# Cross attention and a gated feed-forward layer on 8 cores: first units in quarters, and new orders of scores, values, softmax and splits

## The edit

The first four units (keys 0, queries 0, 1, 2) come in quarters by chunk, the fifth (values 0) in halves; x is loaded ahead of the context and the mask behind the quarters. VectorE instead of GpSimd adds up the rotation of queries 5. On TensorE the scores of pair j + 1 come ahead of attention times values of pair j. ScalarE computes the exponentials of a pair in one go, and reads the heads of pair 0 (heads_high) before it copies the second keys across; VectorE masks and normalises a pair ahead of the low parts of the heads before it. The splits are placed anew between them.

```diff
--- before.py
+++ after.py
@@ -42,8 +42,9 @@
 PROJECTIONS = [u for u in UNITS if u[0] != "o"]
 CHUNKS = 4
 
-BY_CHUNKS = 2
-SLICED = {"q": 1, "k": 1, "v": 0, "o": 0}
+BY_CHUNKS = 4
+BY_HALVES = 5
+SLICED = {"q": 3, "k": 1, "v": 0, "o": 0}
 
 
 SPLIT_UNITS = [u for u in UNITS if u[0] in "vo"]
@@ -59,7 +60,7 @@
 
 ROPES = [u for u in UNITS if u[0] in "qk"]
 NTH_ROPE = {u: n for n, u in enumerate(ROPES)}
-TURNED_BY_VECTOR = [("q", 1), ("q", 3), ("q", 7)]
+TURNED_BY_VECTOR = [("q", 1), ("q", 3), ("q", 5), ("q", 7)]
 TURNED_BY_POOL = [u for u in ROPES if u not in TURNED_BY_VECTOR]
 
 
@@ -135,6 +136,7 @@
 
         raw_in = [sem(f"raw_in{i}") for i in range(RAW)]
         chunk_in = [[sem(f"chunk_in{n}_{c}") for c in range(CHUNKS)] for n in range(BY_CHUNKS)]
+        half_in = [sem(f"half_in{i}") for i in range(2)]
         x_in, c_in, mask_in, rope_in = (sem(n) for n in ("x_in", "c_in", "mask_in", "rope_in"))
         u1_in, v1_in, u2_in, v2_in, b1_in, b2_in = (sem(n + "_in") for n in ("u1", "v1", "u2", "v2", "b1", "b2"))
         out_st = sem("out_st")
@@ -170,7 +172,9 @@
 
             if AT[u] < BY_CHUNKS:
                 return chunk_in[AT[u]][c], 16
-            return raw_in[slot(u)], 16 * (AT[u] // RAW + (slot(u) >= BY_CHUNKS))
+            if AT[u] < BY_HALVES:
+                return half_in[c // 2], 16
+            return raw_in[slot(u)], 16 * (AT[u] // RAW + (slot(u) >= BY_HALVES))
 
         def multiplied(u):
 
@@ -221,15 +225,16 @@
 
         @block.sync
         def _(sp):
+            sp.dma_start(x[:], t["x"]).then_inc(x_in, 16)
             sp.dma_start(cf[:], t["ctxT"]).then_inc(c_in, 16)
             for n in range(BY_CHUNKS):
                 u, g = UNITS[n]
                 for c in range(CHUNKS):
                     sp.dma_start(raw[:, n, c], t["w" + u + "_chunks"][g, c]).then_inc(chunk_in[n][c], 16)
-                    if (n, c) == (0, 0):
-                        sp.dma_start(x[:], t["x"]).then_inc(x_in, 16)
             sp.dma_start(mask_raw[:], t["mask"]).then_inc(mask_in, 16)
-            for n in range(BY_CHUNKS, len(UNITS)):
+            for i in range(2):
+                sp.dma_start(raw[:, BY_CHUNKS, 2 * i:2 * i + 2], t["wv"][0, :, 2 * i:2 * i + 2]).then_inc(half_in[i], 16)
+            for n in range(BY_HALVES, len(UNITS)):
                 u, g = UNITS[n]
                 if n >= RAW:
 
@@ -348,15 +353,17 @@
                 act.wait_ge(*multiplied(("v", i)))
                 copy(v[:, i * E:(i + 1) * E], bank_of(("v", i))).then_inc(v_ok, 1)
 
-            def exp(j, gl):
+            def exp(j):
                 act.wait_ge(sm_max, j + 1)
                 if j:
                     act.wait_ge(tp_full, j)
-                for p in range(2):
-                    for b in range(B):
-                        c = slice(b * S, (b + 1) * S)
-                        ins = nc.scalar.activation(probs[:, p, gl, c], sm[:, p, gl, c], ACT.Exp,
-                                                   bias=rmax[:, p, gl, b:b + 1], accum_out=rsum[:, p, gl, b:b + 1])
+                for gl in range(2):
+                    for p in range(2):
+                        for b in range(B):
+                            c = slice(b * S, (b + 1) * S)
+                            ins = nc.scalar.activation(probs[:, p, gl, c], sm[:, p, gl, c], ACT.Exp,
+                                                       bias=rmax[:, p, gl, b:b + 1],
+                                                       accum_out=rsum[:, p, gl, b:b + 1])
                 ins.then_inc(sm_exp, 1)
 
             def probs_by_keys(j):
@@ -379,35 +386,28 @@
             tables_by_place()
             keys_across(0)
             high(2)
-            exp(0, 0)
             values(0)
-            exp(0, 1)
+            exp(0)
             probs_by_keys(0)
-            keys_across(1)
+            exp(1)
             heads_high(0)
             high(2)
-            exp(1, 0)
-            exp(1, 1)
-            high(2)
+            keys_across(1)
             probs_by_keys(1)
+            high(4)
             values(1)
-            high(2)
+            exp(2)
             heads_high(1)
             high(2)
-            exp(2, 0)
-            exp(2, 1)
+            probs_by_keys(2)
+            high(4)
+            heads_high(2)
+            exp(3)
             high(2)
-            probs_by_keys(2)
-            high(1)
-            heads_high(2)
-            high(1)
-            exp(3, 0)
-            exp(3, 1)
-            high(1)
             probs_by_keys(3)
-            high(1)
+            high(2)
             heads_high(3)
-            high(4)
+            high(2)
             act.wait_ge(ucol_full, 1)
             nc.scalar.activation(ucol[:], UB[:, 0:RANK], ACT.Copy, scale=1.0 / E).then_inc(ucol_ok, 1)
 
@@ -493,7 +493,7 @@
                     dve.wait_ge(mask_ok, 1)
                     dve.wait_ge(fill_ok, 1)
                 else:
-                    dve.wait_ge(sm_exp, 2 * j)
+                    dve.wait_ge(sm_exp, j)
                 dve.wait_ge(s_full, j + 1)
                 nc.vector.copy_predicated(sm[:].rearrange("p h g c -> p h (g c)"),
                                           mask8[:].rearrange("p (h g) c -> p h (g c)", h=2),
@@ -503,7 +503,7 @@
                                      negate=True).then_inc(sm_max, 1)
 
             def normalise(j):
-                dve.wait_ge(sm_exp, 2 * j + 2)
+                dve.wait_ge(sm_exp, j + 1)
                 nc.vector.reciprocal(rinv[:], rsum[:]).then_inc(sm_inv, 1)
                 dve.wait_ge(sm_inv, j + 1)
                 cols = probs[:].rearrange("p h g (b k) -> p (h g b) k", k=S)
@@ -525,37 +525,37 @@
             rope_products(("q", 0))
             rope_products(("q", 1))
             rotate(("q", 1))
+            rope_products(("q", 2))
             low(2)
             masked(0)
-            rope_products(("q", 2))
+            rope_products(("q", 3))
             normalise(0)
-            rope_products(("q", 3))
             rotate(("q", 3))
             rope_products(("k", 1))
+            masked(1)
+            normalise(1)
+            rope_products(("q", 4))
             heads_low(0)
-            masked(1)
             low(2)
-            rope_products(("q", 4))
-            normalise(1)
             rope_products(("q", 5))
+            rotate(("q", 5))
             low(4)
+            masked(2)
+            normalise(2)
+            rope_products(("q", 6))
             heads_low(1)
-            masked(2)
             low(2)
-            rope_products(("q", 6))
-            normalise(2)
             rope_products(("q", 7))
             rotate(("q", 7))
             low(2)
+            masked(3)
             heads_low(2)
-            low(1)
-            masked(3)
-            low(1)
             low(1)
             normalise(3)
             low(1)
+            low(4)
             heads_low(3)
-            low(4)
+            low(2)
 
 
             dve.wait_ge(*multiplied(("o", NG - 2)))
@@ -730,30 +730,29 @@
             scores(0)
             values(0)
             project(("q", 3))
-            project(("k", 1), (0, 1))
+            project(("k", 1))
             transpose_probs(0)
-            project(("k", 1), (2, 3))
+            scores(1)
             attend(0)
-            scores(1)
             project(("q", 4))
             project(("q", 5))
             transpose_probs(1)
             output(0)
             values(1)
+            scores(2)
             attend(1)
-            scores(2)
             project(("q", 6))
             project(("q", 7))
             transpose_probs(2)
             output(1)
+            scores(3)
             attend(2)
-            scores(3)
             output(2)
             output(3)
+            transpose_probs(3)
             output(4, (0, 1))
-            transpose_probs(3)
+            attend(3)
             output(4, (2, 3))
-            attend(3)
             output(5)
             pe.wait_ge(usum_ok, 1)
             nc.tensor.matmul(UB[:, 0:RANK], ones[:], usum[:], start=True, stop=True).then_inc(ucol_full, 1)
```

## What the kernel has to compute

```python
def xattn(query, ctx, position_ids, mask, Wq, Wk, Wv, Wo):
    q, k, v = query @ Wq, ctx @ Wk, ctx @ Wv          # 32, 8 and 8 heads of 128
    q, k = rope(q), rope(k)                           # cos and sin of the positions
    scores = q @ k^T / sqrt(128), masked
    return (softmax(scores) @ v) @ Wo

def ffn(x, U1, V1, U2, V2, b1, b2):
    gate, up = split(x @ U1 @ V1 + b1)                # 512 -> 128 -> 2 x 1376
    return (silu(gate) * up) @ U2 @ V2 + b2           # 1376 -> 128 -> 512

x = x + xattn(layernorm(x), ctx, ...)
x = x + ffn(layernorm(x), ...)
```

## Baseline

| what | before |
|---|---|
| time, median of 3 | 117.25 us (116.77 to 121.02) |
| time of the profiled execution | 117.03 us |
| its span | 115.2 us |
| TensorE busy | 100.1 us, 87% |
| VectorE busy | 66.2 us, 57% |
| ScalarE busy | 50.6 us, 44% |
| GpSimd busy | 21.0 us, 18% |
| moved by DMA | 24.98 MB, 217 GB/s over the span |
| DMA rate, second to fourth of 40 slices | 238, 238, 237 GB/s |
| DMA rate, sixth to sixteenth slice | 313 to 381 GB/s |

### One profiled run, no edit

One profiled execution on the slowest core, in us unless ns is written; L12 is line 12 of the kernel. 1 busy time (PEld: TensorE's weight loads), 2 busy tenths in 40 slices (PEclk: granted clock), 3 DMA queues, 4 the chain that ended last, 5 costly groups with the idle time before them and its releaser, 6 DMA issues.

```text
span 115.2 us, 1903 instructions; the slowest of 8 cores (113.1 to 115.2 us)
## 1 busy us (share of the span) xinstructions
PE 100.1 (87%) x746; PEld 89.9 (78%) x746; DVE 66.2 (57%) x93; ACT 50.6 (44%) x123; POOL 21.0 (18%) x23
## 2 busy tenths in 40 slices
PE   6988938999999999918999993999967998799980
PEld 6978938999899999917779993888835786679960
DVE  0450080085927316999706999969542799736422
ACT  5202203060470239782019697282755695127520
POOL 4140049000040040044300004260000006060000
PEclk9999998599999999997699999999999999999999
DMA  3998999999999999999999639998400000000002
GB/s 81 238 237 297 338 333 330 341 381 313 327 333 347 341 338 324 355 321 330 370 333 333 245 54 341 278 298 274 143 0 0 0 0 0 0 0 0 6 0 91
DMA packets 5608, 24.98 MB, mean 217 GB/s; under 512 B 864, under 2 KB 1344, under 8 KB 3168
## 3 DMA queue, kind: packets, MB, share of 16 engines
q1 hardware_dynamic: 5552, 24.74, 66.8%
q0 software_dynamic: 48, 0.13, 0.3%
HBM read 24.60 MB, written 0.26 MB: 216 GB/s over the span
## 4 chain that ended last, share of the span: by engine, by line
PE 43%; DVE 27%; DMA 10%; ACT 7%; issue 5%; SPq 5%; POOL 1%; DVEq 0%
PE QB L608 14%; DVE wl L435 13%; DMA raw<-wq_d 10%; DVE probs L435 4%; SPq L228 3%; DVE t L435 3%; DVE ol L435 3%; ACT oh L306 3%; PE YB L632 3%; PE YB L631 2%; PE YB L635 2%; PE OB L792 2%; PE TP L679 2%; ACT probs L358 2%; PE OB L695 2%
## 5 line engine op out<-in xcount | busy, mean ns | idle before, releaser
L608 PE MATMUL QB<-xT,raw 128*128 128x128 f32 x256 | 31.6, 286 | 2.3 <-DMA raw<-wq_d 2.3
L608 PEld LDWEIGHTS QB<-xT,raw 128*128 128x128 f32 x256 | 30.7, 201 | 2.7 <-DMA raw<-wq_d 2.5
L435 DVE TENSOR_TENSOR wl<-raw,wh 128x1024 fp32r<-128x1024 f32 x20 | 26.3, 1354 | 9.8 <-ACT wh L306 9.8
L306 ACT ACTIVATE wh<-raw 128x1024 fp32r<-128x1024 f32 x20 | 20.1, 1049 | 7.8 <-DMA raw<-wv_d 5.6
L358 ACT ACTIVATE probs<-sm,rmax 128x64 f32<-128x64 f32 x32 | 10.7, 335 | 9.0 <-DVE rmax L502 9.0
L280 POOL TENSOR_TENSOR qT<-t 128x512 f32<-128x512 f32 x5 | 7.3, 1453 | 35.9 <-DVE t L435 35.9
L631 PE MATMUL YB<-wh,oh 128*128 128x512 f32 x28 | 12.2, 437 | 0.0
L632 PE MATMUL YB<-wh,ol 128*128 128x512 f32 x28 | 11.8, 421 | 0.0
L435 DVE TENSOR_TENSOR t<-QB,cos 128x512 f32<-128x512 f32 x9 | 6.2, 684 | 9.0 <-PE QB L608 9.0
L635 PE MATMUL YB<-wl,oh 128*128 128x512 f32 x28 | 9.3, 416 | 0.0
L679 PE MATMUL TP<-ident,probs 128*128 128x128 f32 x16 | 2.6, 283 | 6.3 <-DVE probs L435 6.3
(11 more groups left out here) (114 smaller groups left out, 152.6 us busy)
## 6 DMA issues: line engine op xcount, KB each, us to landing
raw<-wo_d SPq DMA_DIRECT2D x8, 1024.0 KB, 13.4
raw<-wq_d SPq DMA_DIRECT2D x7, 1024.0 KB, 19.1
raw<-wv_d SPq DMA_DIRECT2D x2, 1024.0 KB, 18.0
v<-v_d SPq DMA_DIRECT2D x1, 1376.0 KB, 11.7
raw<-wk_chunks_d SPq DMA_DIRECT2D x4, 256.0 KB, 6.6
raw<-wq_chunks_d SPq DMA_DIRECT2D x4, 256.0 KB, 8.0
raw<-wk_d SPq DMA_DIRECT2D x1, 1024.0 KB, 20.6
raw<-u_d SPq DMA_DIRECT2D x1, 640.0 KB, 10.5
```

Source lines behind the costliest of these rows:

```text
L306: return nc.scalar.activation(dst, src, ACT.Copy)
L435: return nc.vector.tensor_tensor(o, a, b, op)
L608: return nc.tensor.matmul(dst[:, n // 2, n % 2], raw[:, slot(u), c, n * P:(n + 1) * P], src[:, c, :], start=start, stop=c == CHUNKS - 1, s ...
```

## Expected

TensorE, busy 100.1 of 115.2 us, was taken as the bound up to the end of attention; 2.3 + 1.6 + 6.3 + 1.3 = 11.5 us, less 1.5 and 1.5, left 8.5 us: 108.7 us, between 105 and 113.5.

## On the chip

Faster: a run takes 6.8% less time than it did.

The changed kernel took 110.3 us in the median (108.72 to 118.1, 4 runs), the kernel before 119.04 us (116.77 to 121.02, 4 runs); the ratio is 0.9325, 95% interval 0.9155 to 0.9496. Executions in which one die ran at a clearly lower clock than the other, or that took over 1.5% more than the fastest of their kernel, are left out of all ratios and stay in the medians, so 108.72 and 109.53 us stand against 117.25 and 116.77 us here, and the profiled execution of the changed kernel, 111.06 us with both dies at the same clock, is itself of the second kind. At the ratio, the 117.25 us of before become 117.25 x 0.9325 = 109.3 us.

A forecast was written before the change was run, and what follows sets the result against it.

The forecast's parts named there:

- softmax term: Transposes of the probabilities: 6.3 us of TensorE waits for VectorE, most expected gone, plus 1.3 us of lower clock.
- 1.5 us set aside for new waits: Taken off the gain because VectorE is nearly full in two stretches and gets less time for output weights' low parts.
- strongest way to the other side: VectorE and ScalarE, in strict order, stand in a normalise or split lacking input: 118 us; within 2% had chance 0.08.
- the front: Second queries, multiplied in quarters as they land: 2.3 us of TensorE wait and 1.6 us of low clock should go.
- slower transfers: Quarters come at 238 GB/s, not 335, delaying later units by 1 to 2 us; 1.5 us taken off the gain.

## Afterwards

### Why the prediction was right, and where it was not

**The outcome.** Forecast were 108.7 us, between 105 and 113.5. Measured were 110.3 us, or 109.3 by the ratio of 0.9325. The main cause is the new order of the softmax on VectorE and ScalarE (mask and normalisation, and the exponentials, ahead of the splitting of heads and weights): TensorE waited 6.3 us for normalised probabilities before and 0.3 us after on the slowest core, and with the new orders alone (old transfers) all cores took 65.8 us from the first scores to the last output product, where the kernel before takes 73.4. That run's times, 109.98 and 110.54 us, are nearly the time of the full change.

**The softmax term was right in size.** The forecast took 6.3 us of waits and 1.3 us of lower clock, 7.6 us in all; the orders alone brought 73.4 - 65.8 = 7.6 us. The 1.5 us set aside for new waits were not lost with the orders alone.

**The closeness of the sum is in part luck.** The forecast gain was 8.5 us, the measured one 117.25 - 109.3 = 7.9 us. For the orders the forecast had 7.6 - 1.5 = 6.1 us, and they brought 7.6; for the transfers it had 2.4 us, and alone they brought 1.1. The two errors nearly cancel.

**The reason given for the softmax term was half right.** The forecast named scores ahead of values on TensorE and the exponentials ahead of the heads on ScalarE. With values put back ahead of scores, and all else changed, the kernel still took 110.83 us, ratio 0.9425: some 1 to 2.3 us hang on TensorE's order. The forecast left out VectorE's own list. In the kernel before, VectorE masked pair 1 only 3.3 us after its scores and normalised it 8.3 us after them; in the changed kernel these are 0.1 and 4.6 us. With the normalisation of two pairs put back late in the changed kernel, waits of 2.2 us twice returned and the ratio was 0.973 (0.9439 to 1.0021). It does not do it alone either: moved early in the kernel before, with the mask still behind the low part of the heads and the exponentials still behind keys, heads and splits on ScalarE, it gave 1.0165 (0.9916 to 1.0414). VectorE then stood still 2.83 us in each of two normalisations, and the low parts and the last pair came late. This is the strongest way to the other side that the forecast named, an engine that stands in a normalisation whose input is not there. The changed kernel has the same two standstills of 2.83 us; it can afford them because mask and exponentials start earlier. That both the mask's place and ScalarE's order are needed for this is read from the traces; no run moves either alone.

**Not seen: the collision.** Before, two of the four normalisations ran beside a GpSimd addition and took 1.75 us each, not 0.69. The new place avoids that; 2 x 1.06 = 2.1 us of the 6.3 us of waits may be of this kind. It is not the main cause: with the normalisation put back late in the changed kernel the collision stayed away (0.69 us each) and two waits of 2.2 us came all the same, and with it early in the kernel before the collision was gone as well and nothing was gained. No run took the collision away and changed nothing else.

**The step that was mis-sized is the front.** The forecast counted 2.3 + 1.6 us for the second queries in quarters, less 1.5 us for slower transfers: 2.4 us. The mechanism held: the wait is gone, and the first scores start 2.0 us earlier in the mean. It could not be 3.9 us on all cores: the 1.6 us of lower clock were read from the slowest core, and three of the eight had no lower clock there before; and three cores of the changed kernel wait 1.7 to 2.1 us for the table of the rotation first (before, two waited 1.2 and 2.1 us). At the end it is worth less still. With the new transfers alone the kernel took 0.9907 (0.9853 to 0.9961) of the time before, 1.1 us. Under the new orders the last output product comes at 91.9 us in the mean with the new transfers and at 91.5 with the old ones. The price of slower transfers was about right as the delay of supply, 1.1 us by 30 us; but the rates it was read from are not all as given: the second to fourth slices before moved 238, 237 and 297 GB/s, not 238, 238 and 237.

**Where the earlier start went.** From the first scores to the last output product the changed kernel takes 67.9 us in the mean, 2.1 more than with the old transfers. About 0.5 us of this lies at the first values, up to 2.7 us on one core and 1.0 on the slowest, as the forecast expected; 1.5 us lie behind the start of the last scores, which it did not expect. The trace of the changed kernel leads these back to one unit: the split of output unit 1 starts, as the unit lands, at 52.9 to 56.3 us, depending on the core, while ScalarE and VectorE, in fixed order, must split it before they do pair 2; on the slowest core this leads to a new wait of 2.2 us for queries 7 and a clock of 0.83 behind it. The forecast expected new waits at the low parts of the output weights instead. With queries 7 rotated ahead of those low parts the wait was gone and the ratio 0.9221 (0.9151 to 0.929), which points to about 1 us of what was given back.

**Left open:** whether the quarters bring anything on top of the new orders. In the times, 0.939 without them and 0.9325 with them can't be told apart.

### What to carry to other kernels

When two engines hand a softmax back and forth in fixed lists, look at what stands between its steps on both; here, moving the normalisation alone turned the wait for it into a standstill that pushed other work back. The same standstill did no harm in the changed kernel, where it came earlier: look at how long after its input each step starts, not only at who waits. A start that is 2 us earlier was kept under the old orders (1.9 of 2.2 us in the mean at the last product) and not under the new ones, where a load further on came too late: so find the first instruction that waits for a transfer in an engine's list, and what urgent work stands behind it. And measure the distance between two fixed instructions on every core: here it agreed within 0.12 us over the eight cores of before and within 0.04 us over those with the new orders alone, far finer than the times of the whole.

### What was not expected of the hardware

- One VectorE instruction on 128x512 fp32 with both inputs in SBUF took 1.75 us where a GpSimd addition of 1.26 us started 0.06 to 0.07 us before it, and 0.69 us elsewhere, on all eight cores of before.
- A wait of TensorE is not always followed by a lower clock. With the old transfers and new orders, core 0 waited 2.05 us for the second queries and then took 7.41 us for two projections, full pace; core 7 of the kernel before waited 2.30 us and took 9.04 us. With the normalisation late, core 0 waited 2.2 us twice and kept a clock of 1.00 in all stretches from 40 to 80 us.
